# Rotary rotation on GpSimd from one copied product, and the transformer's preparation placed inside the first mixture of experts

## The diff under test

Before, each of A.q, A.k, C.q and C.ck is followed by a second product with the weights of the partner dimensions (A.qr, A.kr, C.qr, C.ckr); VectorE multiplies each of the two by its table out of the bank, and GpSimd adds them. After, there is one product; ScalarE copies it out of the bank, and GpSimd makes both multiplications, fetching the partner half from the other 64 partitions, and the sum. The partner weights are no longer loaded. ScalarE also takes the values of the context out of their bank, which VectorE did. The order of a step is another one. `prepare` is gone: the first mixture loads its tables during routing and its own waits, computes the gains and shifts on TensorE before and after its experts, and measures and normalises the first sequence; the other three are normalised in the transformer's first step. The transformer's constants are set in that step too, and the context comes turned from the host.

```diff
 ORDER = """
-    S M C.attT M*2 S*2 C.proj S*2 M C.ck C.stats S M*2 C.ckr S*2 PV S A.weights C.apply S PV M*2 S*3 C.lnT M*3
...
-    S*2 CM PV OC A.lnT M*3 S*2 CM A.q CM S PV S M S A.qr S CM S M*2 S C.maxT M S*2 N S A.send_q M PV S A.k S M
-    A.kr M*2 S M A.send_k PV DS R.read_q DS M*3 N DS PV OC M*2 C.weights M DS*2 N DS M R.read_k M*2 DS*2 DPV M
-    DS M DS M DS M*2 DOC M DS*2 DPV DS*2 M DOC M*2 DN DS*2 DOC DPV M.maxT DS*3 DN*2 DOC DPV A.v DN
+    C.attT A.weights M*2 S*2 C.proj S M S*2 M C.stats M S*2 PV S M C.ck S*2 PV S C.apply M S M S C.lnT M*2 C.ckr
...
+    A.q S CM OC CM N C.send_q CM*2 S*2 M PV M C.maxT M S*2 A.qr M A.k S*2 M PV S M S*2 M*2 S*2 A.kr M DS PV DS
+    M*3 DS OC PV M DS*2 M DS M*2 DS M N DS*2 M*2 DPV M DS*2 M N DOC A.send_q DS M DS DOC M DPV R.read_q DN DS*2
+    M*3 DS E.weights A.send_k DS DPV DOC M DN DS R.read_k DS M.maxT DS A.v DPV C.weights DOC DN*2
 """
...
-            def cut(n):
+            def cut(n, table):
...
-                    wait_l_read(pool, st, piece)
+                    total, i = st.at("ROPE", piece)
+                    wait_l_read(pool, st, product_of[piece[:2]])
+                    x = raw[i % 2]
+                    nc.gpsimd.tensor_tensor(own[:, 0:w], x[:, 0:w], rope[:, table, 0:w], ALU.mult)\
+                        .then_inc(partner_made, 1)
+                    pool.wait_ge(partner_made, total * 3 + 1)
+                    nc.gpsimd.tensor_tensor(partner[0:64, 0:w], x[64:P, 0:w], rope[64:P, table + 1, 0:w], ALU.mult)\
+                        .then_inc(partner_made, 1)
+                    pool.wait_ge(partner_made, total * 3 + 2)
+                    nc.gpsimd.tensor_tensor(partner[64:P, 0:w], x[0:64, 0:w], rope[0:64, table + 1, 0:w], ALU.mult)\
+                        .then_inc(partner_made, 1)
+                    pool.wait_ge(partner_made, total * 3 + 3)
                     nc.gpsimd.tensor_tensor(roped[:, 0:w], own[:, 0:w], partner[:, 0:w], ALU.add)\
                         .then_inc(rope_summed, 1)
...
-                ("A", "q"): l_job(feature_major(w_a, 0)), ("A", "qr"): l_job(feature_major(w_a, 1)),
-                ("A", "k"): l_job(feature_major(w_a, 2)), ("A", "kr"): l_job(feature_major(w_a, 3)),
-                ("C", "q"): l_job(feature_major(w_c, 1)), ("C", "qr"): l_job(feature_major(w_c, 2)),
-                ("A", "v"): l_job(values), ("C", "ck"): l_job(cross_keys(3)), ("C", "ckr"): l_job(cross_keys(4)),
+                ("A", "q"): l_job(feature_major(w_a, 0)), ("A", "k"): l_job(feature_major(w_a, 1)),
+                ("C", "q"): l_job(feature_major(w_c, 1)),
+                ("A", "v"): l_job(values), ("C", "ck"): l_job(cross_keys(2)),
...
+            def take_product(n, w=SEQ):
+                def run(st, piece):
+                    total, i = st.at("ROPE", (piece[0], n, 0))
+                    act.wait_ge(l_ready, st.at("L", piece)[0] + 1)
+                    wait(act, rope_summed, total - 1)
+                    nc.scalar.activation(raw[i % 2][:, 0:w], l_bank(st, piece)[:, 0:w], ACT.Copy)\
+                        .then_inc(l_read["LA"], 1)
+                return run
...
-            def rope_half(out, table, second, w=SEQ):
-                def run(st, piece):
-                    dve.wait_ge(l_ready, st.at("L", piece)[0] + 1)
-                    if not second:
-                        wait(dve, rope_summed, st.at("ROPE", (piece[0], piece[1] + "r", 0))[0])
-                    nc.vector.tensor_tensor(out[:, 0:w], l_bank(st, piece)[:, 0:w], rope[:, table, 0:w], ALU.mult)\
-                        .then_inc(l_read["LV"], 1)
-                return run
...
                 for b in REST:
+                    hidden(b)
+                dve.wait_ge(o_free, len(FIRST) + SLOTS + 2)
+                add_expert(0)
+                measure(0)
...
+                dve.wait_ge(rstd_steps, 2)
+                dve.wait_ge(measured, 3)
+                for t in range(QT):
+                    v.tensor_scalar(start.h[:, t, :], x_sb[:, t, :], start.mv[:, t, 0:1], start.rstd[:, t:t + 1],
+                                    ALU.subtract, ALU.mult)
+                add_expert(3)
...
         slot_attention(nc, x_sb, ident, passed, ins)
-        shared_moe(nc, x_sb, ident, ins)
-        transformer(nc, x_sb, ident, passed, ins)
+        start = Start(Memory(nc, ctx, "tf"))
+        shared_moe(nc, x_sb, ident, start, ins)
+        transformer(nc, x_sb, ident, start, passed, ins)
```

More of the change, by code:

```diff
@@ L729, in loop_steps, with transformer @@
         run(Step(s))
-def transformer(nc, x_sb, ident, passed, ins):
+def transformer(nc, x_sb, ident, start, passed, ins):
     with ExitStack() as ctx:
@@ L765, in transformer @@
         width = {"q": SEQ, "k": SEQ, "cq": SEQ, "ck": CK}
+        raw = [sb(f"raw{i}", [P, SEQ]) for i in range(2)]
         own = sb("own", [P, SEQ])
@@ L774, in transformer @@
         hid = sb("hid", [P, 4, SEQ])
-        w_a = sb("w_a", [P, 5, D])
-        w_c = sb("w_c", [P, 6, D])
+        w_a = sb("w_a", [P, 3, D])
+        w_c = sb("w_c", [P, 4, D])
         w_e = sb("w_e", [P, 9, D])
@@ L813, in transformer @@
         att_thread = {"B": "C", "D": "E"}
-        rope_thread = {"q": "A", "k": "A", "cq": "C", "ck": "C"}
+        product_of = {("A", "qr"): ("A", "q", 0), ("A", "kr"): ("A", "k", 0), ("C", "qr"): ("C", "q", 0),
+                      ("C", "ckr"): ("C", "ck", 0)}
         def run_plan(pieces, plan=PLAN):
@@ L847, in set_ones, with first_step @@
             return eng.memset(t[64:P, :, :].rearrange("p h t -> p (h t)").bitcast(I32), 0x3F803F80)
+        def first_step(st):
+            return st.l is None and st.s0 == -2
         def c0(st, thread):
@@ L856, in _, with set_up, rstd_rest @@
         def _(pool):
-            set_ones(nc.gpsimd, k_hat[0]).then_inc(setup_done, 1)
+            nc.gpsimd.memset(minus_half[:, :], -0.5).then_inc(setup_done, 1)
             pool.wait_ge(setup_done, 1)
[L859 to L863, removed]
+            def set_up():
+                set_ones(nc.gpsimd, k_hat[0]).then_inc(setup_done, 1)
+                pool.wait_ge(setup_done, 2)
+                nc.gpsimd.memset(v_aug[:, :, :, :, :], 1.0).then_inc(setup_done, 1)
+                nc.gpsimd.memset(cv0[:, :, :], 1.0).then_inc(setup_done, 1)
+                nc.gpsimd.memset(cv1[:, :, :], 1.0).then_inc(setup_done, 1)
+                pool.wait_ge(setup_done, CONSTANTS)
+            def rstd_rest():
+                pool.wait_ge(x_steps, 2)
+                rest = slice(QT, TILES)
+                nc.gpsimd.tensor_scalar(start.rstd[:, rest], start.mv[:, rest, 1], LN_EPS, None, ALU.add)\
+                    .then_inc(rstd_x_steps, 1)
+                pool.wait_ge(rstd_x_steps, 1)
+                nc.gpsimd.tensor_tensor(start.rstd[:, rest], start.rstd[:, rest], start.minus_half[:, rest], ALU.pow)\
+                    .then_inc(rstd_x_steps, 1)
             def rstd_of(st, piece):
@@ L873, in rstd_of @@
                     .then_inc(rstd_done[t], 1)
-            def cut(n):
+                if t == "A" and first_step(st):
+                    pool.wait_ge(rstd_done["A"], 1)
+                    set_up()
+            def cut(n, table):
                 w = width[n]
@@ L893, in run @@
                     nc.gpsimd.tensor_tensor(p[:, 2, :], rest[:, 0:w], p[:, 1, :], ALU.subtract).then_inc(step, 1)
+                    if n == "k" and first_step(st):
+                        rstd_rest()
                 return run
@@ L1228, in att_out, with cross_values @@
                 nc.scalar.activation(att_t[piece[0]][:, :], l_bank(st, piece)[:, :], ACT.Copy).then_inc(l_read["LA"], 1)
+            def take_product(n, w=SEQ):
[6 more added lines that the diff above has]
+                return run
+            def cross_values(st, piece):
+                l_ps = l_bank(st, piece)
+                act.wait_ge(l_ready, st.at("L", piece)[0] + 1)
+                nc.scalar.activation(cv0[:, :, 0:HD], l_ps[:, 0:D].rearrange("p (h d) -> p h d", h=HEADS), ACT.Copy)
+                for j in range(4):
+                    r = slice(32 * j, 32 * j + 32)
+                    last = nc.scalar.activation(
+                        cv1[r, :, 0:HD], l_ps[r, D:2 * D].rearrange("p (g j d) -> p g j d", g=HG, j=4)[:, :, j, :],
+                        ACT.Copy)
+                last.then_inc(l_read["LA"], 1)
             def scores(st, piece):
@@ L1304, in ln_apply @@
                 last.then_inc(xh_done[t], 1)
-            def rope_half(out, table, second, w=SEQ):
-                def run(st, piece):
-                    dve.wait_ge(l_ready, st.at("L", piece)[0] + 1)
-                    if not second:
-                        wait(dve, rope_summed, st.at("ROPE", (piece[0], piece[1] + "r", 0))[0])
-                    nc.vector.tensor_tensor(out[:, 0:w], l_bank(st, piece)[:, 0:w], rope[:, table, 0:w], ALU.mult)\
-                        .then_inc(l_read["LV"], 1)
-                return run
[L1315 to L1323, removed]
```

(171 more changed lines are left out.)

170 lines of the change are left out of this document (26 added, 144 removed).

## What the kernel has to compute

```python
def _rope(x):                       # head size 8, so halves of 4
    ang = arange(L)[:, None] * inv
    x1, x2 = (x[..., :half], x[..., half:])
    return concatenate([x1 * cos - x2 * sin, x1 * sin + x2 * cos], axis=-1)

def transformer(x, noise_emb, context):        # x: 4 x 512 x 128, 16 heads, 6 layers
    for i in range(6):
        xn = adaln(x, noise_emb, n1)           # layer norm, gain and shift from the condition
        q, k, v = split(xn @ qkv_w[i].T)
        x = x + attn(_rope(q), _rope(k), v) @ so_w[i].T
        xn = adaln(x, noise_emb, n2)
        q, k, v = xn @ cq_w[i].T, context @ ck_w[i].T, context @ cv_w[i].T
        x = x + attn(_rope(q), _rope(k), v) @ co_w[i].T
        xn = adaln(x, noise_emb, n3)
        x = x + gelu(xn @ f1_w[i].T + f1_b[i]) @ f2_w[i].T + f2_b[i]

x = x + slot_attention(cond, ctx, layernorm(x))
x = x + top1_mixture(layernorm(x))             # the first mixture
x = x + transformer(layernorm(x), cond, ctx)   # where most of the time goes
x = x + expert_choice_mixture(layernorm(x))    # the second mixture
```

## Baseline

| what | value |
|---|---|
| median of 3 runs | 2991.83 us (2980.86 to 3001.18) |
| profiled execution, its span | 2986.04 us, 2984.2 us |
| PE busy | 2637.3 us (88%) |
| DVE busy | 2065.9 us (69%) |
| ACT busy | 1659.0 us (56%) |
| POOL busy | 676.1 us (23%) |
| mean granted TensorE clock | 0.934 |

### Profiler output for the unedited kernel

The page is one execution under the profiler, slowest core; times in us unless marked ns, Lnnn a source line. Parts: engine busy times, 40 slices in busy tenths (PEclk is TensorE's granted clock), DMA queues, the critical chain, the costliest instruction groups (busy, mean ns, idle before and its releaser), DMA issues. The chain is left out here.

```text
span 2984.2 us, 56173 instructions
## 1 busy us (share of the span) xinstructions
PE 2637.3 (88%) x15462; PEld 1198.3 (40%) x15463; DVE 2065.9 (69%) x5181; ACT 1659.0 (56%) x2916; POOL 676.1 (23%) x903
## 2 busy tenths in 40 slices
PE   5659747799999999999999999999999999997698
PEld 3345521234433444333443434434344343432276
DVE  7763446678777877778777787777877778752345
ACT  4642202456666666666666666666666666663244
POOL 4532221212122222212222122221212212111000
PEclk9979856899999999999999999999999999997689
DMA  0013221121222212212122121221212222111000
GB/s 34 1 32 107 76 70 43 48 68 43 64 73 54 78 39 69 73 52 76 40 72 73 50 74 42 73 70 53 65 51 73 59 64 63 48 30 29 11 11 25
DMA packets 82610, 162.12 MB, mean 54 GB/s; under 512 B 28374, under 2 KB 69170, under 8 KB 76754
## 3 DMA queue, kind: packets, MB, share of 16 engines
q1 hardware_dynamic: 81298, 156.49, 18.9%
q0 software_dynamic: 1024, 2.10, 0.2%
HBM read 119.95 MB, written 36.25 MB: 52 GB/s over the span
## 5 line engine op out<-in xcount | busy, mean ns | idle before, releaser
L1241 ACT ACTIVATE tf_probs<-tf_s_ps 128x512 f32<-128x512 f32 x2016 | 1122.8, 595 | 675.5 <-PE tf_s_ps L1152 438.7
L1328 DVE TENSOR_REDUCE tf_neg_maxM<-tf_m_ps 128x1 f32<-128x512 f32 x1536 | 966.9, 682 | 282.7 <-PE tf_m_ps L1124 279.7
L1152 PE MATMUL tf_s_ps<-tf_q_hat,tf_k_hat 76*128 76x512 bf16 x1536 | 530.2, 390 | 90.4 <-DMA tf_q_hat<-tf_max_partsM 50.3
L1124 PE MATMUL tf_m_ps<-tf_k_hat,tf_q_hat 73*128 73x512 bf16 x1536 | 510.6, 395 | 35.8 <-DMA tf_k_hat<-tf_mask_rows 26.2
L1178 PE MATMUL tf_o_ps<-tf_probs,tf_v_aug 128*9 128x512 f32 x3072 | 399.4, 598 | 0.4 <-ACT tf_probs L1241 0.2
L1336 DVE TENSOR_REDUCE tf_neg_maxC<-tf_m_ps 128x3 f32<-128x480 f32 (+2 forms) x552 | 311.0, 615 | 32.8 <-PE tf_m_ps L1135 31.4
L1152 PEld LDWEIGHTS tf_s_ps<-tf_q_hat,tf_k_hat 76*128 76x128 bf16 x1536 | 142.2, 98 | 443.1 <-ACT tf_probs L1241 266.0
L1124 PEld LDWEIGHTS tf_m_ps<-tf_k_hat,tf_q_hat 73*128 73x128 bf16 x1536 | 143.5, 98 | 335.4 <-DVE tf_neg_maxM L1328 195.7
L883 POOL TENSOR_TENSOR tf_roped<-tf_own,tf_partner 128x512 f32<-128x512 f32 (+1 forms) x96 | 103.8, 1081 | 400.5 <-DVE tf_partner L1311 400.5
L1135 PE MATMUL tf_m_ps<-tf_ck_hat,tf_cq_hat 73*128 73x160 bf16 x1536 | 179.6, 239 | 11.9 <-DMA tf_cq_hat<-tf_cq_rows 4.3
L1135 PEld LDWEIGHTS tf_m_ps<-tf_ck_hat,tf_cq_hat 73*128 73x128 bf16 x1536 | 118.6, 99 | 143.3 <-DVE tf_neg_maxC L1336 63.6
(11 more groups left out here) (349 smaller groups left out, 3498.7 us busy)
## 6 DMA issues: line engine op xcount, KB each, us to landing
tf_q_hat<-tf_q_rows SPq DMA_DIRECT2D x24, 1152.0 KB
tf_k_hat<-tf_k_rows SPq DMA_DIRECT2D x72, 384.0 KB
tf_cq_hat<-tf_cq_rows SPq DMA_DIRECT2D x24, 1152.0 KB
tf_q_rows<-tf_parts_q SPq DMA_DIRECT2D x24, 384.0 KB, 2.6
tf_k_rows<-tf_parts_k SPq DMA_DIRECT2D x24, 384.0 KB, 2.5
tf_cq_rows<-tf_parts_cq SPq DMA_DIRECT2D x24, 384.0 KB, 2.5
tf_ck_hat<-tf_ck_rows SPq DMA_DIRECT2D x72, 120.0 KB
moe_w_in<-in_m_in_dram SPq DMA_DIRECT2D x8, 512.0 KB, 6.9
```

What stands on the lines that cost most here:

```text
L1124: mm(m_banks[st.bank_of("M", piece)][:, :], q_hat[b][0:ROWS_MAX, head, q * P:(q + 1) * P], k_hat[b][0:ROWS_MAX, head, :], start=True, stop ...
L1152: last = mm(out[:, :], k_hat[b][0:ROWS_ALL, head, kt * P:(kt + 1) * P], q_hat[b][0:ROWS_ALL, head, :], start=True, stop=True)
L1241: nc.scalar.activation(probs[c % PROBS][:, :], s_banks[st.bank_of("S", piece)][:, :], ACT.Exp)\
L1328: nc.vector.tensor_reduce(neg_max["M"][:, piece[2]:piece[2] + 1], m_banks[st.bank_of("M", piece)][:, :], AX.X, ALU.max, negate=True).then_ ...
```

## Forecast, written ahead of the run

The prediction took TensorE to set the pace in the steady part, busy 1907.91 of 2000 us. It summed 2992 - 55 (products) - 25 (preparation) to about 2910 us, between 2850 and 2970, faster by over 1% with 0.82.

## Timing with the edit

The edit cost 1.6% of the run time.

The kernel after takes 3034.91 us (median of 4 runs, 3030.96 to 3049.74) against 2992.07 us before: the ratio is 1.0161, 95% interval 1.0127 to 1.0195. It is slower by 1.6%. The profiled execution took 3049.74 us (span 3047.9 us, granted clock 0.913), the longest of the four.

A forecast was written before the change was run, and what follows sets the result against it.

The forecast's parts named there:

- A rotation is done about 3 us later, which the new order must hide: In each transformer rotation, GpSimd's three passes add some 12 us a unit; the new order hides the lateness before row transfers.
- TensorE sets the pace; 55 of its 81 us come back: In the transformer's steady part, removed second products save TensorE at most 3.4 us a unit, 81 us over 24; 55 kept.
- the context key: In each transformer unit, dropping the second product of the 160-column context key saves TensorE about 0.3 us.
- 5 us a unit longer would give 3010 us: Slower side: TensorE stands 5 us longer each unit for late rows or ScalarE, taking back 120 us; slower had chance 0.07.
- ScalarE's copies stand between exponentials that TensorE waits for: In the transformer's units, ScalarE's added copies delay exponentials; the reason given for keeping only 55 of 81 us.
- The preparation gains 25 us: Before the transformer, most of the 32.7 us between first statistics moves under the first mixture, gaining 25 us.

## Review

### Why the prediction was wrong

The main cause: GpSimd finishes each rotation later, the rows of queries and keys leave later, and TensorE spends more time at half its clock. With the same GpSimd passes moved behind the cuts, so that the rows left early (queries and keys then rotated wrongly), the kernel took 2950.3 us against 3034.9: 85 us, more than the whole loss. Over units 3 to 22 (a unit is one sequence in one layer) TensorE ran at half clock for 34 us before the change, 157 us after it and 51 us with the passes moved; the mean unit took 93.8, 96.8 and 92.9 us.

- **A rotation is done about 3 us later, which the new order must hide.** This is the step that failed: the sum has no term for the late rows, nor for the clock. With the preparation moved, but rotation, products and order as before, the kernel took 2962.7 us, so the new rotation with its order cost 72 us where the sum had a gain of 55. In one unit of each kernel, the time from the end of the last product to the end of the last cut was 10.3 us for the self queries (6.3 before) and 14.4 us for the self keys (6.5 before): 4 and 8 us later, not 3. The two are rotated back to back on GpSimd, at 9.4 us each (1878.05 to 1887.5 us for one of them), so the keys bear the delay of both. In that place GpSimd has no idle time, though it is busy only 32% of the span. Before the change TensorE came to the key rows 18.7 us after their transfer was issued, and only 10.0 us after it in a unit after the change, where it waited 1.83 us. The new order hides much: with the order of before the same rotation took 3187.6 us. It does not hide all.

- **TensorE sets the pace; 55 of its 81 us come back.** The size was near what the products are worth at a full clock, but the time did not show it. With the products computed twice, TensorE's 3.4 us a unit put back, units at full clock average 94.5 us against 92.2: 2.3 of 3.4 us, the two thirds that I took. That is luck, as my reason for them, ScalarE's copies, did not hold (below). (One of the terms, the context key, was 0.45 us a unit by its 19.0 us in the steady part before, both products together; I had 0.3.) The kernel took 3037.1 us all the same, since with the products back TensorE waited less for rows (12.1 us between 700 and 2700 us, the steady part, not 26.7) and stood at half clock for 34 us, not 157. Against the kernel before hardly anything is left of the gain: a unit at full clock took 92.6 us before and 92.5 after. The Trainium skill, in Perfetto Trace Analysis, section Identifying the Most-Contended Engine, says that the busy share of matmuls is not a good measure of how close a kernel is to the roofline. The trace agrees: of 2000 us TensorE was busy 1873.60 us after and 1892.45 us with the products put back, nearly the same, though the two differ by 2.3 us a unit at full clock and by their clocks.

- **5 us a unit longer would give 3010 us.** This was the slower way that I named; I gave slower a chance of 0.07. Late rows came, and a unit grew by 3.2 us in the profiled execution (96.5 for 93.3 us), but not because TensorE stood longer: its waits for rows are no longer in sum than before (26.7 us at three places against 30.4 us, in the same 2000 us). I had reckoned a wait by its own length, and what costs most is the clock. One stop of 2.15 us was followed by 6.6 us at 0.50, and a unit with a mean clock of 0.86 took 109.0 us where one at 1.00 took 92.5. Of the 157 us at half clock, 31 us follow stops for the rows of keys or cross queries, 85 us come where the cross scores begin, and 41 us follow a stop once in four units that the kernel before has too. The Trainium skill, in TensorE: Matmul & The Clock Gate, section HAM oscillation, describes waits for transfers that throw TensorE back to the slow clock again and again. The trace agrees in part: nine of the 18 falls follow a stop for a transfer.

- **ScalarE's copies stand between exponentials that TensorE waits for.** This was my reason for taking off 26 us. With the copies on VectorE the kernel took 3028.5 us, and a unit at full clock 92.1 us. The interval of its ratio (1.0050 to 1.0168) overlaps that of the kernel after (1.0127 to 1.0195), so the copies are at most a small part of the cause.

- **The preparation gains 25 us.** Right: with it alone the kernel took 2962.7 us, 27.5 us less than the kernel before. In the kernel after, the first statistics of the transformer came 28.5 us earlier.

What stays open: even with the rows early the kernel was only 12 us under the one with the preparation alone (2950.3 against 2962.7), and a unit at full clock 91.1 us. What sets that length was not isolated, nor was the way from the late rows to the falls of the clock at the cross scores. The profiled execution also lost 10 us behind the last unit's turning of the self row maxima (363.3 us to the end against 353.5), which was not followed up.

### What to carry to other kernels

Work taken from the busiest engine can come back as waits of that engine: find how long before its use each transfer is issued, and count removed work as slack that is lost there. Compare units at the same granted clock before comparing totals: two kernels here took the same time, 3034.9 and 3037.1 us, one with shorter units and the other with the better clock. An engine that is idle two thirds of the time can still be the late one, where two of its chains follow each other. Before passes are moved to a slower engine, do them once in a place where they delay nobody: the difference is the price of the delay alone.

### What was not expected of the hardware

- A GpSimd multiplication over 64 partitions took as long as one over 128: 1265 ns and 1271 ns for 512 float32 columns. Two half passes therefore cost twice one whole pass.
- A stop of TensorE of 2.15 us was followed by 6.6 us at half the granted clock. By the rate of the next 9.0 us (48 matmuls) the 22 matmuls in them would have taken 4.1 us, an estimate, so the fall cost about as much as the stop. Falls came behind stops as short as 0.6 us too, and none behind one of 2.6 us.
- VectorE's normalising pass of the second norm (128x128 float32) took 602 ns where it took 408 ns before. It lies beside GpSimd's rotation of the context keys; with the partner passes left out it took 480 ns, and with them moved away 482 ns. What slows it was not tested further.
